# Score stacks of the first attention assembled by transfers inside the SBUF instead of selector products

## What was changed

The 16 stack steps (three selector products on TensorE and an eviction by ScalarE each), the selectors and their clearing fall away. 24 transfers inside the SBUF, each 64 rows of 512 bfloat16 into 8 rows of 8 x 512, copy the parts into the stacks: 14 issued by SyncE, 10 by ScalarE. ScalarE's copy of the turned Q and K weights puts the channels in the order that makes this one slice per slot and half. GpSimd fills QS with zeros and KS with bfloat16 ones. The maxima rows move from 48 and 49 to 0 and 1. SyncE's loads are cut in two: those from Wq and Wk of the second attention on (wmod of the second layer excepted) are issued after the stacks' transfers. The first `s1` waits for all 24 transfers.

```diff
@@ -30,10 +30,10 @@
 GUB = -(-GU // P)
 WCOLS = GUB * C + I0
-SLOTS_Q = {0: [(0, 3)], 1: [(3, 5)], 2: [(5, 6)]}
-SLOTS_K = {0: [(0, 1), (3, 4), (5, 6)], 1: [(1, 2), (4, 5)], 2: [(2, 3)]}
-MROW = 6 * D0
-KROWS = MROW + 2
+SLOTS_Q, SLOTS_K = (0, 0, 0, 1, 1, 2), (0, 1, 2, 0, 1, 0)
+MROW, SROW = 0, 2
+STACKS = 2 * 2 * len(SLOTS_Q)
+ONES_BF16 = 1.0 + 0x3F80 / 2.0 ** 23
 H1, D1, F1 = 16, 64, 128
...
@@ -50,16 +50,14 @@
 def early_order():
-    names = "load consts silu_c identities norm_q turn_wu selectors fold_qkv warm_exp scale_q consts2 mod0_cols turn_q0 cols_q modulate_q qkv".split()
+    names = "load consts silu_c identities norm_q turn_wu fold_qkv warm_exp scale_q consts2 mod0_cols turn_q0 cols_q modulate_q qkv stacks load_rest".split()
     quant = [("quant_w", n) for n in range(FIRST_QUANT)]
     return [(name, 0) for name in names] + quant[:EARLY_QUANT] + [("split", 0)] + quant[EARLY_QUANT:]
-SETUP = [("stack", n) for n in range(2 * NPAIR)]
-SETUP[4:4] = [("mod0_rows", 0)]
-SETUP += [("wout", 0), ("mod1_cols", 0), ("mod1_rows", 0)]
+SETUP = [("mod0_rows", 0), ("mod1_cols", 0), ("mod1_rows", 0), ("wout", 0)]
 LATE = [("weights0", n) for n in range(3)]
...
@@ -83,11 +81,12 @@
                 order.extend([(name, r) for at, name in ((0, "pv_out"), (2, "group"), (4, "divide0")) if (p - 9) % 8 == at])
         done[0] += count
-    order += [setup.pop(0), setup.pop(0)]
+    order += setup[0:3]
+    del setup[0:3]
     for u in range(0, units, 2):
         order.append(("s1", u))
         order.append(("s1", u + 1))
-        for _ in range(2 + (u >= 12)):
+        for _ in range(int(u >= 8)):
             if setup:
                 order.append(setup.pop(0))
         if u >= 2:
...
@@ -385,12 +382,18 @@
         LATE_BANKS = [bank[1], bank[2]]
         FFN_BANKS = ((1, 2, 6), (3, 4, 7), (1, 2, 7), (3, 4, 7))
         PREP_BANKS = [bank[5], bank[0]]
-        STACKED = [SETUP.index(("stack", n)) + 1 for n in range(2 * NPAIR)]
+
+        def stack_rows(s, slot, b):
+
+            return (QS, KS)[s][64 * b + SROW + D0 * slot:64 * b + SROW + D0 * slot + D0, :, :]
+
+        def split_rows(s, slot, b):
+
+            return parts[64 * b:64 * b + 64, 3 * s + (SLOTS_Q, SLOTS_K)[s][slot], :]
         @block.sync
         def _(sp):
             def load(k):
-                wo_rows = a["L1_attn_Wo"].rearrange("(g x s d) c -> x d g s c", g=4, x=4, s=2)
                 for dst, src, to in (
                         (xin[:, :, :], a["L0_attn_x"].rearrange("o (i p) c -> p (o i) c", p=P), "x_in"),
                         (raw_wu, a["L0_attn_W_qkv_u"].rearrange("(s p) r -> p s r", s=3), "wu0_in"),
...
@@ -403,13 +406,32 @@
                         (raw_gu[:, 3:5, :], a["L0_ffn_w_up"][32:288].rearrange("(q p) c -> p q c", p=P), "ffn_in"),
                         (raw_gu[0:64, 5, :], a["L0_ffn_w_up"][288:I0], "ffn_in"),
                         (raw_d, a["L0_ffn_w_down"], "ffn_in"),
-                        (raw_wov, a["L0_attn_W_o_v"], "wo0_in"),
+                        (raw_wov, a["L0_attn_W_o_v"], "wo0_in"), (raw_mod[:, 1], a["L1_wmod"], "mod1_in")):
+                    sp.dma_start(dst, src).then_inc(S[to], 16)
+
+            def stacks(k):
+
+                sp.wait_ge(S["stack_clear"], 1)
+                sp.wait_ge(S["hi_ready"], 1)
+                for slot in (0, 1, 2):
+                    for b in range(2):
+                        sp.dma_start(stack_rows(0, slot, b), split_rows(0, slot, b)).then_inc(S["stack_in"], 16)
+                sp.wait_ge(S["split_ready"], 2)
+                for slot in (3, 4, 5):
+                    for b in range(2):
+                        sp.dma_start(stack_rows(0, slot, b), split_rows(0, slot, b)).then_inc(S["stack_in"], 16)
+                sp.wait_ge(S["split_ready"], 4)
+                for b in range(2):
+                    sp.dma_start(stack_rows(1, 2, b), split_rows(1, 2, b)).then_inc(S["stack_in"], 16)
+
+            def load_rest(k):
+                wo_rows = a["L1_attn_Wo"].rearrange("(g x s d) c -> x d g s c", g=4, x=4, s=2)
+                for dst, src, to in (
                         (raw_q, a["L1_attn_Wq"], "l1q_in"), (raw_k, a["L1_attn_Wk"], "l1q_in"),
                         (rawK[0:D1, 0, :, 0:D1], a["L1_attn_Kq"][0::2].rearrange("h d f -> d h f"), "l1q_in"),
                         (rawK[D1:P, 0, :, D1:P], a["L1_attn_Kq"][1::2].rearrange("h d f -> d h f"), "l1q_in"),
                         (rawK[0:D1, 1, :, 0:D1], a["L1_attn_Kk"][0::2].rearrange("h d f -> d h f"), "l1q_in"),
                         (rawK[D1:P, 1, :, D1:P], a["L1_attn_Kk"][1::2].rearrange("h d f -> d h f"), "l1q_in"),
-                        (raw_mod[:, 1], a["L1_wmod"], "mod1_in"),
                         (wv1[:, :], a["L1_attn_Wv"], "l1v_in"),
                         *((wo1[32 * x:32 * x + 32, s::2, :], wo_rows[x][:, :, s], "l1v_in") for x in range(4) for s in range(2)),
                         (wg1[:, :], a["L1_ffn_Wg"], "moe_in"),
...
@@ -450,7 +472,9 @@
                 step(nc.gpsimd.memset(ident[:, :], 0.0))
                 nc.gpsimd.affine_select(out=ident[:, :], in_=ident[:, :], compare_op=ALU.not_equal, fill=1.0,
                                         base=0, pattern=[[-1, P]], channel_multiplier=1).then_inc(S["ident_ready"], 1)
-                nc.gpsimd.memset(right[:, 13312:16384], 0.0).then_inc(S["sel_clear"], 1)
+                step(nc.gpsimd.memset(right[:, 0:2048], 0.0))
+                nc.gpsimd.memset(right[:, 4096:6144], ONES_BF16).then_inc(S["stack_clear"], 1)
+                pool.wait_ge(S["stack_clear"], 1)
                 step(nc.gpsimd.memset(expo[:, :], -0.5))
                 step(nc.gpsimd.memset(eps_f[:, :], EPS_F))
                 nc.gpsimd.memset(raw_gu[64:P, 5, :], 0.0).then_inc(S["pad_clear"], 1)
...
@@ -557,7 +581,11 @@
             def turn_wu(k):
                 act.wait_ge(S["wuT_ps"], 1)
-                nc.scalar.copy(wuT[:, :], bank[0][0:R0, :]).then_inc(S["wuT_ready"], 1)
+                nc.scalar.copy(wuT[:, 2 * C:], bank[0][0:R0, 2 * C:])
+                for s in range(2):
+                    ins = nc.scalar.copy(wuT[:, s * C:(s + 1) * C].rearrange("r (b d j) -> r b d j", b=2, d=D0),
+                                         bank[0][0:R0, s * C:(s + 1) * C].rearrange("r (j b d) -> r b d j", b=2, d=D0))
+                ins.then_inc(S["wuT_ready"], 1)
             def fold_qkv(k):
                 act.wait_ge(S["fold_ps"], 1)
...
@@ -573,15 +601,23 @@
                     act.wait_ge(S["qk_ps"], s + 1)
                     nc.scalar.copy(parts[:, 3 * s, :], bank[s][:, :]).then_inc(S["hi_ready"], 1)
+            def stacks(k):
+
+                act.wait_ge(S["stack_clear"], 1)
+                act.wait_ge(S["hi_ready"], 2)
+                for slot in (0, 3, 5):
+                    for b in range(2):
+                        act.dma_start(stack_rows(1, slot, b), split_rows(1, slot, b)).then_inc(S["stack_in"], 16)
+                act.wait_ge(S["split_ready"], 3)
+                for slot in (1, 4):
+                    for b in range(2):
+                        act.dma_start(stack_rows(1, slot, b), split_rows(1, slot, b)).then_inc(S["stack_in"], 16)
+
             def setup(n):
                 act.wait_ge(S["set_ps"], n + 1)
                 src = SETUP_BANKS[n % 3]
                 kind, k = SETUP[n]
-                if kind == "stack" and k % 2 == 0:
-                    ins = nc.scalar.copy(QS[:, k // 2, :], src[:, :])
-                elif kind == "stack":
-                    ins = nc.scalar.activation(KS[:, k // 2, :], src[:, :], ACT.Identity, bias=ones_rows[:, :])
-                elif kind == "mod0_rows":
+                if kind == "mod0_rows":
                     ins = nc.scalar.copy(rows0[:, :, :].rearrange("p k c -> p (k c)"), src[:, :])
                 elif kind == "wout":
                     ins = nc.scalar.copy(wout[:, :], src[:, 0:C])
...
@@ -766,18 +802,6 @@
                 dve.wait_ge(S["ident_ready"], 1)
                 nc.vector.tensor_copy(identb[:, :], ident[:, :])
-                nc.vector.tensor_reduce(ones_rows[:, :], ident[:, :].rearrange("p (b r) -> p b r", b=2)[:, :, MROW:KROWS], AX.XY, ALU.add)
-
-            def selectors(k):
-
-                dve.wait_ge(S["sel_clear"], 1)
-                for kind, slots in enumerate((SLOTS_Q, SLOTS_K)):
-                    for part, spans in slots.items():
-                        for lo, hi in spans:
-                            dst = sel[:, kind, part].rearrange("p h (n d) -> p h n d", d=D0)[:, :, lo:hi, :]
-                            src = ident[:, :].rearrange("p (h d) -> p h d", d=D0).unsqueeze(2).broadcast_to([P, H0, hi - lo, D0])
-                            ins = nc.vector.tensor_copy(dst, src)
-                ins.then_inc(S["sel_ready"], 1)
             def normed(kind, x, tiles=range(NT)):
                 for i in tiles:
...
@@ -820,10 +844,11 @@
                 for s in range(2):
                     dve.wait_ge(S["hi_ready"], s + 1)
```

(21 more changed lines are left out.)

## The computation

```python
h = _layernorm(x) * (1 + ca) + sa
qkv = h @ W_qkv_v.T @ W_qkv_u.T
q, k, v = jnp.split(qkv, 3, axis=-1)          # each (B, 512, 16 heads, 8)
scores = jnp.einsum('bhtd,bhsd->bhts', q, k) * scale
attn = softmax(scores); y = attn @ v; y @ W_o_v.T @ W_o_u.T
# then: gated residual, FP4 feed-forward, second attention, second layer's experts
```

## The kernel as it stood

| what | value |
|---|---|
| time, median of 3 runs | 280.72 us (279.28 to 300.13) |
| profiled execution, its own time | 280.46 us |
| its span, slowest core | 278.4 us |
| spans of the eight cores | 275.0 to 278.4 us |
| PE busy / DVE busy / ACT busy | 232.7 / 218.5 / 139.6 us |
| HBM read | 7.46 MB |
| share of the chain that ended last: PE / DVE / issue / POOL / ACT / DMA | 50 / 26 / 7 / 7 / 6 / 2% |

### One profiled run, no edit

How to read it: one execution, slowest core, us unless ns; L and a number is a source line. 1 busy time by engine, 2 the same in 40 slices (tenths; PEclk the granted TensorE clock), 3 DMA queues, 4 the chain that set the end, 5 groups by cost and what they waited for, 6 DMA issues and landing times.

```text
span 278.4 us, 5533 instructions; the slowest of 8 cores (275.0 to 278.4 us)
## 1 busy us (share of the span) xinstructions
PE 232.7 (84%) x2103; PEld 161.9 (58%) x2103; DVE 218.5 (78%) x490; ACT 139.6 (50%) x268; POOL 107.9 (39%) x107
## 2 busy tenths in 40 slices
PE   1879979989896887528859969999987999899993
PEld 0433433333343573215638757878676989789992
DVE  6887767899987699989989797778886676567554
ACT  2437756788874646523545546454532252442320
POOL 5714171000011002588988888787775000100000
PEclk9999968999998999957997999999999999999998
DMA  5999900000000000000000000000000000000000
GB/s 108 246 200 186 308 28 1 4 1 3 3 1 0 4 1 0 0 0 1 2 0 2 0 4 2 0 2 2 0 2 2 2 5 0 0 2 19 0 0 21
DMA packets 9961, 8.10 MB, mean 29 GB/s; under 512 B 3600, under 2 KB 8784, under 8 KB 9936
## 3 DMA queue, kind: packets, MB, share of 16 engines
q1 hardware_dynamic: 9504, 7.74, 11.5%
q10 hardware_dynamic: 432, 0.02, 0.1%
HBM read 7.46 MB, written 0.26 MB: 28 GB/s over the span
## 4 chain that ended last, share of the span: by engine, by line
PE 50%; DVE 26%; issue 7%; POOL 7%; ACT 6%; DMA 2%; SPq 1%; ACTq 0%; DVEq 0%
PE bank L1052 44%; DVE left L956 3%; DVE left L939 3%; DVE fsum L932 2%; DVE fmin L925 2%; POOL left L537 2%; POOL left L528 2%; POOL left L530 2%; DVE right L759 2%; ACT right L625 2%; PE bank L1297 2%; DVE xn L795 1%; DMA left<-in_L_attn_W_o_u 1%; DVE fmax L926 1%; DVE right L747 1%
## 5 line engine op out<-in xcount | busy, mean ns | idle before, releaser
L1052 PE MATMUL bank<-right 128*32 128x256 f32 (+3 forms) x496 | 53.9, 371 | 6.8 <-DMA right<-NMT 2.2
L831 DVE TENSOR_REDUCE NM<-bank 128x1 f32<-128x512 f32 x64 | 40.7, 683 | 9.4 <-PE bank L1052 9.3
L1052 PEld LDWEIGHTS bank<-right 128*32 128x32 f32 (+2 forms) x496 | 20.3, 105 | 36.6 <-issue 11.8
L625 ACT ACTIVATE right<-bank 128x512 f32<-128x512 f32 x64 | 34.6, 595 | 10.3 <-PE bank L1052 10.2
L537 POOL TENSOR_TENSOR left<-left,frec 128x1024 f32<-128x1024 f32 x16 | 30.6, 1910 | 4.8 <-DVE frec L933 4.7
L669 ACT ACTIVATE left<-left 128x1024 f32<-128x1024 f32 x16 | 16.9, 1057 | 29.8 <-POOL left L530 29.8
L1052 PE MATMUL bank<-right,w 128*128 128x256 f32 x128 | 30.6, 382 | 0.3 <-DVE right L1018 0.3
L1052 PE MATMUL bank<-left,right 128*32 128x128 f32 x672 | 21.7, 275 | 5.4 <-DVE left L939 5.3
L710 ACT ACTIVATE right<-bank 128x256 f32<-128x256 f32 x32 | 12.2, 384 | 26.5 <-PE bank L1052 21.7
L1018 DVE TENSOR_TENSOR right<-right,bank 128x256 f32<-128x256 f32 x32 | 13.3, 420 | 15.3 <-ACT right L710 15.1
L1052 PEld LDWEIGHTS bank<-left,right 128*32 128x32 f32 x672 | 17.4, 110 | 13.4 <-DVE left L939 10.4
(11 more groups left out here) (209 smaller groups left out, 433.4 us busy)
## 6 DMA issues: line engine op xcount, KB each, us to landing
w<-in_L_ffn_W SPq DMA_DIRECT2D x2, 1024.0 KB, 11.9
left<-in_L_attn_Wq SPq DMA_DIRECT2D x1, 512.0 KB, 6.1
left<-in_L_attn_Wk SPq DMA_DIRECT2D x1, 512.0 KB, 7.0
wv<-in_L_attn_Wv SPq DMA_DIRECT2D x1, 512.0 KB, 5.2
wo<-in_L_attn_Wo SPq DMA_DIRECT2D x8, 64.0 KB, 4.8
right<-NMT SPq DMA_DIRECT2D x32, 1.0 KB
left<-in_L_wmod SPq DMA_DIRECT2D x1, 384.0 KB, 7.6
xin<-in_L_attn_x SPq DMA_DIRECT2D x1, 256.0 KB, 4.1
```

The lines of the kernel that those rows point to most:

```text
L625: nc.scalar.activation(PT[:, 2 * (q % 2):2 * (q % 2) + 2, x, :], bank[3 + p % 3][:, :].rearrange("p (c t) -> p c t", c=2), ACT.Exp, scale= ...
L831: nc.vector.tensor_reduce(NM[:, i, h:h + 1], bank[u % 3][:, :], AX.X, ALU.max, negate=True).then_inc(S["s1_red"], 1)
L1052: return nc.tensor.matmul(o, l, r, start=start, stop=stop)
```

## Timing with the edit

New time over old: 1.0731, so slower.

The changed kernel takes 300.22 us (median), before 280.05 us in the same comparison: ratio 1.0731, 95% interval 1.0668 to 1.0794. One of the four runs of the kernel before was in the chip's slower state (300.13 us), and the ratio leaves it out. The profiled execution took 300.19 us, its span is 298.5 us; the cores lie between 293.9 and 298.5 us, each 18 to 22 us above its span before.

A forecast was written before the change was run, and what follows sets the result against it. Bound: the first second-pass score product, waiting for maxima transfers behind the late weights in the sync queue. Its shift of 10 us gives 280.7 + 10 = 290.7 us; expected 290 us, between 285.5 and 295.

The forecast's parts named there:

- Where the loss acts: First second-pass score product, behind the maxima transfers: moves from 37.4 to about 47.4 us, shift carried to the end.
- The late weights: Sync queue: 5.77 MB from Wq on, issued near 21.5 us, take 24.7 us at 234 GB/s, drained near 47.
- The removed stack steps: TensorE and ScalarE: without 16 steps some 2 us fall away, but units start later; maxima ready near 32, as before.
- The stack transfers' own cost: After the last split near 18.8 us: two more issues at 0.43 to 0.6 us, landing 2.9 us; stacks near 24.5.
- The clock: TensorE's clock, 0.50 after the wait in the run before, was taken to cost the same again.

## Review

### Why the prediction was wrong in size and right in direction

The main cause of the measured 20 us is that the first maxima transfers stand in SyncE's queue behind 5.77 MB of weights, which the change issues only after the stack transfers. With the 3.15 MB of expert weights issued after the maxima transfers, and nothing else changed, the kernel took 288.4 instead of 300.2 us.

- **Where the loss acts: right.** The prediction placed it ahead of the first product of the second pass, carried whole to the end. From that product to the end the profiled cores took 240.9 us before and 241.3 us after; the product moved from 37.5 to 57.2 us, where the prediction had 47.4.
- **The late weights: right in mechanism, 2 us short in size.** It priced them as 5.77 MB at the 234 GB/s of before, 24.7 us, and had the product 25.9 us after their first issue. With only the loads moved, and TensorE's stacks kept, the product came at 46.4 us, 28.0 us after that issue, and the kernel took 288.5 us, 9.0 more than before.
- **The removed stack steps: right that they pay nothing.** ScalarE lost 10 us of work and TensorE 5, all of it ahead of a point that waited for a transfer. The stretch from the first score product to the copy of the first maxima fell from 11.2 to 7.5 us, more than the 2 us of the prediction; but the maxima, copied at 41.4 us, then waited for SyncE until 46.0 us.
- **The stack transfers' own cost: the step that failed.** The prediction gave each transfer the issue time and one landing of 2.9 us, and none for its bytes; it had the stacks ready at 24.5 us, the weights' data from 22.7 and the queue drained at 47. Measured: the last of SyncE's 14 issues ended at 24.6, not 21.5 us, as an issue took 0.60 to 0.79 us; the stacks landed at 33.8; the queue drained at about 56. Before the weights joined, the 1.57 MB ran at 0.54 to 0.57 share and 93 to 128 GB/s, because each transfer has 8 rows on its writing side. Written to 64 rows of a free stretch instead (the stacks then stay empty of parts), the same bytes and lines ran at about 0.88 share and 200 GB/s and landed at 25.8 us.
- **The clock: right for the second pass.** TensorE was granted 0.50, its lower level of 1.2 GHz, while it waited, and the longest piece at the start of the second pass took 4.76 us in both kernels. What the prediction did not have is that the longer idle time put the score products of the first pass at 0.50 too, 0.60 us each against 0.38 us; as the wait for SyncE ended later, that did not show in the time.

The Trainium skill, in DMA: Bandwidth & Descriptors, section Why a DMA increments its semaphore by 16 and not by 1, says that a transfer runs on the largest number of engines up to 16 that divides the slowest dimension of both its patterns. For 8 rows against 64 that is 8 engines, for 64 against 64 it is 16; the shares of 0.56 and 0.88 agree with it. The runs changed the number of rows written and the number of engines together; rows written as a cause by itself were not tried apart.

Against the forecast of 47.4 us the product was 9.8 us late. The first issue of the weights came at 24.66 instead of 21.5 us: 3.2 us. From that issue to the product it took 28.0 us with the loads' order alone (2.1 us more than forecast), 29.4 us with the stack transfers written to 64 rows (another 1.4), and 32.6 us with 8 rows (another 3.1). So some 7.7 of the 9.8 us are the stack transfers' issues and bytes.

Against the kernel before, the 19.8 us by which the product moved divide as follows. With the loads' order alone it came 8.9 us later. With the stack transfers added, but written to 64 rows, it came another 7.2 us later (53.57 against 46.37 us), of which 5.8 us are the later first issue of the weights (24.15 against 18.38 us) and 1.4 us are not split further. Writing to 8 rows adds the last 3.7 us (57.23 against 53.57 us). These are products of the slowest core of each run, and the cores of one run lie 3 to 6 us apart once the weights are late. The kernels' times over before divide a little otherwise: 9.0, another 6.0 and another 5.1 us. Each part is known to about 1.5 us.

There was a second bound below the first. With the expert weights out of the way, the stacks' landing at 33.5 us and VectorE's maxima behind it let the second pass begin at 45.1 us, 7.6 us later than before. So each cure alone gives less than its share: writing to 64 rows brought the stacks 8 us forward and the time only 4.8 us down, from 300.2 to 295.5. Both together brought 282.6 us, near the 280.4 us of before. From the first product of the second pass to the end these two kernels, whose stacks hold only zeros and ones, took 239.2 and 240.9 us, so that the missing data did not make them faster by more than 2 us.

That it is the place in the queue and not the load on the engines was shown by issuing only the first four small maxima transfers from ScalarE, with all weights unchanged: they landed at 49.6 instead of 57.1 us while the weights ran until about 54 us, and the kernel took 293.0 us. The Trainium skill, in DMA: Bandwidth & Descriptors, section Queues, rings and completion order, says that an engine takes turns between the queues that it has work for. The landing agrees: it came before the end of the weights, but 6.16 us after the last issue, against about 1 us with hardly anything else to move. The Trainium skill, in DMA: Bandwidth & Descriptors, section Issuing engines are not separate DMA queues, says that issuing from several engines only saves the sequencer's time. Part of the gain was of that kind, since SyncE came free only at 46.0 us; but there its first maxima issue was then held 6.65 us more, and the small transfer landed only just behind the last of the weights ahead of it, so the measurement goes further than that sentence.

### What to carry to other kernels

A transfer has three prices, and all three belong in the sum: its issue (0.6 to 0.7 us here), its landing (1 us beside nothing, 3 us beside the last weights and 6 us beside weights in full flow here) and its bytes at the rate that its shape allows; look at the outer size of both sides, 8 rows here gave half the rate of 64. When a change puts transfers or loads ahead of others in a queue, ask which small, urgent transfer is issued last in that queue: it pays for every byte before it. Engine work that lies ahead of such a wait brings nothing when it is removed.

### What the runs showed of the hardware

- An issue behind megabytes of weights in the same queue can hold the issuing engine: SyncE's first maxima issue took 6.65 us in the changed kernel and 5.89 us with the loads' order alone, against 0.56 us for the median one. Both times it ended some 3 us before the weights did (52.69 us, share 0.97 until 56; 41.87 us, share 0.75 or more until 45).
- An issue of 64 KB inside the SBUF took 0.60 to 0.79 us on SyncE and 0.63 to 1.26 us on ScalarE with 8 rows written, that of a large weight load mostly 0.43 us.
- A small VectorE subtraction of 128x8, 0.17 us elsewhere, took 2.23 us (44.50 to 46.73) while a GpSimd product of 128x1024 ran from 44.37 to 46.71, with the expert weights issued late. In the kernel before, the same subtraction took 0.72 us (27.53 to 28.25) beside a GpSimd product from 27.49 to 28.22. Both times it ended with GpSimd's; the cause was not tried.
